# Reordering projections, normalisation and the logarithm step inside a chunk of a selective-scan layer with routed experts, one Trainium2 core

## The chip, the core and the metric

The kernel is one program on one core of a Trainium2 chip. The metric is the device time of the whole program in microseconds (us). Three runs of the kernel before took 687.52 to 689.11 us, with a median of 687.68 us.

## What is computed

The input x has 2 sequences of 2048 tokens with 128 features. The first layer is a selective state-space layer with a residual, the second sends every token to one of 8 small networks.

```python
x = x + attn(_layernorm(x))      # attn: the selective-scan layer below
xn = layer_norm(x, ln_g, ln_b)
u, z = split(xn @ in_proj_w)                         # 256 + 256 features
u = silu(depthwise_causal_conv(u, conv_w, conv_b))   # 4 taps
dt, Bm, Cm = split(u @ x_proj_w)                     # 8, 16, 16
delta = softplus(dt @ dt_proj_w + dt_proj_b)
h_t = exp(delta_t * A) * h_(t-1) + delta_t * Bm_t * u_t   # 256 features x 16 states
y_t = sum_n h_t * Cm_t
out = ((y + u * D) * silu(z)) @ out_proj_w ; return residual + out
x = x + ffn(_layernorm(x))       # ffn: argmax of x @ centroids.T picks one of 8 experts per token
```

## The kernel before, in words

`mamba_layer` cuts the 4096 tokens into 8 chunks of 512 columns (`CHUNKS`), numbered 0 to 7 below by `f`. The 256 features times 16 states of a chunk are 32 tiles (`K`) of 128 partitions by 512 columns, numbered by `k`; 4 tiles (`J`) make a group `gr`, and 8 groups a chunk. `expert_layer` follows behind a barrier and is not touched.

Each engine has its own instruction stream, written by hand, and the streams meet through semaphores. `walk` (L238) calls each engine's `body(f, ...)`: chunk 0 as straight code, chunks 1 to 5 as a hardware loop, chunks 6 and 7 as straight code. The flags `first`, `second` and `finish` say which work of other chunks a body takes along: the work for chunk f+2, for chunk f+1 and for chunk f-1.

- VectorE (L533) takes the tiles in pairs: two multiplies `mul` into the banks `dbu` (L489), two scans `scan` (L504). Tiles 0 to 3 of chunks 1 to 7 have no multiply here (GpSimd makes that product). Two `gate` instructions (L477) stand ahead of tiles 10 and 26. A scan waits for the decay of its tile from ScalarE, at tiles 0, 8, 16 and 24 for the states' sums that free the ring `h` of 16 tiles, and a group's first multiply waits for the group's spread of `w` by TensorE.
- TensorE (L920): `spread_w(f, gr)` (L818) copies the rows of `w` for a group over the partitions, into the bank `w_ps[gr % 2]`. `sum_states(f, pair)` (L829) sums the states of two groups, 8 matrix products, once GpSimd has multiplied them by C. For later chunks it runs `transpose_x` (L772), `project_u` (L782, the convolution as 4 products for each half), `project_z` (L791), `project_bc_dt` (L798) and `project_delta` (L810); the last one needs the 40 projected rows `bc` back from ScalarE. These five share the two banks `pa`. `project_out(f-1)` (L861) closes the chunk before.
- ScalarE (L727): `exp_tile` (L670) makes the decay of tile k, up to 8 tiles ahead of the scans (`DA_RING`). Between them stand `normalise` and `norm_out`, `bc_out` (L618, copies `bc` out of the bank `pa[1]`), the three steps of softplus (`softplus_parts`, `softplus_exps`, `softplus_logs`), the SiLU activations, `base_out` and `x1_out`. The functions Exp, Ln and SiLU are in different tables, and `to_exp`, `to_silu` and `softplus_logs` load them.
- GpSimd (L395): for every group a copy of the last column (`carry`, L406) and the multiply by C (`h`, L414), between them four steps of softplus (L364 to L375) and the product for tiles 0 to 3 of the next chunk (L383).
- SyncE issues the transfers that spread B, C, delta and w over the partitions.

In the last two chunks TensorE and ScalarE also turn the experts' weights (`turn`, `turned_out`) and, in chunk 7, score the tokens against the centroids: `score_step` m on TensorE transposes two blocks, `score_out_step` m on ScalarE copies them out, for m = 0 behind tile 4 of chunk 7.

## Time and profile before

| what | value |
|---|---|
| median of three runs | 687.68 us |
| time of the profiled execution | 687.83 us |
| its span, first to last instruction | 686.1 us |
| chunks 0 to 7 (first multiply to last scan) | 50.1 to 528.8 us |
| `expert_layer`, first to last instruction | 538.4 to 686.1 us |
| mean granted TensorE clock | 0.868 of full speed |

The profile is of one execution. A row of the timeline gives start, length, engine, line, operation, the tiles it writes and reads, how many like instructions are merged in it, and in brackets the engine's idle time before it and what ended that. A row for several fp32 matrix products counts two passes for each on TensorE. All rows are of the kernel before, with its line numbers.

### The profile page before, as it was taken

What the parts mean: (1) busy time and instruction counts of PE and PEld (TensorE: products, weight loads), DVE (VectorE), ACT (ScalarE), POOL (GpSimd) and SP (SyncE); (2) the same over time, 40 slices, a digit from 0 to 9 for tenths busy, and PEclk for the clock granted to TensorE, in tenths of its full rate; (3) what the DMA queues carried; (4) which work ended last, traced back from release to release, by engine and by line L of the source; (5) the groups of instructions that cost most, each with busy time, mean ns of one, the idle gap of its engine ahead of it and who ended that gap; (6) DMA issues with size and microseconds to landing.
All of it is one profiled execution on the core that took longest, in us unless ns stands there. A gap on an engine that the chain in (4) does not pass through costs nothing. (4 is left out here: it accounts for less than half of the span.)

```text
span 686.1 us, 8892 instructions
## 1 busy us (share of the span) xinstructions
PE 476.6 (69%) x1985; PEld 235.8 (34%) x1985; DVE 559.2 (82%) x950; ACT 376.2 (55%) x660; POOL 506.5 (74%) x289
## 2 busy tenths in 40 slices
PE   0886747795596679468747957585888523987874
PEld 0343211331132124113312411242343412987763
DVE  3369999699969969996998899999999692665553
ACT  1578934962667477358736754963562101655552
POOL 5504899589859976995997699799756444677774
PEclk9998967898889779898987988988899655999998
DMA  7083534503611460353146035714702398877760
GB/s 181 6 163 93 116 69 99 98 15 90 134 25 43 99 122 0 86 117 61 31 99 134 0 69 155 164 41 98 245 1 122 112 261 280 300 289 290 259 227 17
DMA packets 47308, 82.53 MB, mean 120 GB/s; under 512 B 9453, under 2 KB 18993, under 8 KB 47024
## 3 DMA queue, kind: packets, MB, share of 16 engines
q1 hardware_dynamic: 42752, 76.51, 41.9%
q0 software_dynamic: 2496, 4.76, 2.8%
q10 hardware_dynamic: 2032, 0.95, 0.6%
q8 instruction: 9, 0.15, 0.1%
q14 instruction: 19, 0.16, 0.1%
HBM read 31.46 MB, written 9.45 MB: 60 GB/s over the span
## 5 line engine op out<-in xcount | busy, mean ns | idle before, releaser
L414 POOL TENSOR_TENSOR h<-h,bc_rep 128x2048 f32<-128x2048 f32 x63 | 285.1, 4525 | 12.2 <-POOL carry L406 12.2
L504 DVE TENSOR_TENSOR_SCAN h<-da,carry,dbu 128x512 f32<-128x512 f32 x228 | 279.6, 1271 | 4.8 <-PE y_ps L844 3.4
L844 PE MATMUL y_ps<-h,gather 128*32 128x512 f32 x496 | 134.7, 693 | 50.0 <-POOL h L414 50.0
L489 DVE TENSOR_TENSOR dbu<-w_ps,bc_rep 128x512 f32<-128x512 f32 x228 | 146.2, 691 | 27.1 <-PE w_ps L826 27.1
L681 ACT ACTIVATE da<-delta_rep,a_rep 128x512 f32<-128x512 f32 x228 | 148.7, 711 | 4.0 <-DVE h L504 3.3
L826 PE MATMUL w_ps<-w,spread 128*128 (+1 forms) x114 | 63.5, 640 | 39.6 <-DVE h L504 23.7
L787 PE MATMUL pa<-xn_t,w_tap 128*128 (+1 forms) x128 | 73.3, 728 | 18.9 <-ACT ln_relu L633 18.0
L844 PEld LDWEIGHTS y_ps<-h,gather 128*32 128x32 f32 x496 | 29.7, 125 | 153.0 <-issue 88.2
L406 POOL COPY carry<-h 128x4 f32 (+1 forms) x63 | 11.9, 190 | 76.3 <-DVE h L504 76.3
L1204 POOL DMA_INDIRECT rows<-x_rows,id_in x39 | 38.2, 979 | 22.7 <-DMA x_rows<-x_ext 11.1
L1215 POOL DMA_INDIRECT out<-done_rows,id_out x39 | 39.7, 1018 | 17.8 <-DVE done_rows L1363 9.0
L787 PEld LDWEIGHTS pa<-xn_t,w_tap 128*128 128x128 f32 x128 | 29.3, 236 | 60.6 <-issue 59.3
L1481 PE MATMUL f_bank<-xhat_t,now 128*128 128x128 f32 x312 | 45.3, 291 | 1.3 <-ACT xhat_t L1398 1.3
L1342 DVE TENSOR_SCALAR xhat<-rows 128x128 f32<-128x128 f32 x39 | 14.5, 371 | 38.6 <-DMA rows<-x_rows,id_in 38.5
L1398 ACT ACTIVATE xhat_t<-f_bank,now 128x128 f32<-128x128 f32 x39 | 17.8, 458 | 47.7 <-PE f_bank L1470 47.3
L826 PEld LDWEIGHTS w_ps<-w,spread 128*128 128x128 f32 x114 | 19.7, 198 | 68.7 <-DVE h L504 28.7
L1492 PE MATMUL f_bank<-now,hidden_t 128*128 128x128 f32 x312 | 42.2, 279 | 0.0
L1481 PEld LDWEIGHTS f_bank<-xhat_t,now 128*128 128x128 f32 x312 | 40.3, 202 | 2.0 <-issue 1.9
L681 ACT ACTIVATE dbu<-delta_rep,a_rep 128x512 f32<-128x512 f32 x14 | 9.7, 692 | 56.1 <-DVE h L504 56.1
L1492 PEld LDWEIGHTS f_bank<-now,hidden_t 128*128 128x128 f32 x312 | 38.7, 195 | 0.0
L1414 ACT ACTIVATE hidden_t<-f_bank,now 128x128 f32<-128x128 f32 x78 | 24.4, 364 | 21.0 <-PE f_bank L1481 21.0
L383 POOL TENSOR_TENSOR ln_relu<-e,bc_rep 128x2048 f32<-128x2048 f32 x7 | 31.6, 4521 | 0.0
(198 smaller groups left out, 691.6 us busy)
## 6 DMA issues: line engine op xcount, KB each, us to landing
now<-record SPq DMA_DIRECT2D x39, 579.0 KB, 3.8
bc_rep<-bc_scratch SPq DMA_DIRECT2D x32, 512.0 KB, 10.3
delta_rep<-delta SPq DMA_DIRECT2D x256, 64.0 KB, 2.0
record<-w_turned SPq DMA_DIRECT2D x2, 2048.0 KB, 11.4
x_rows<-x_ext SPq DMA_DIRECT2D x4, 532.0 KB, 9.7
x_ext<-in_L_attn_x SPq DMA_DIRECT2D x4, 512.0 KB, 9.0
xn_t<-in_L_ffn_W SPq DMA_DIRECT2D x1, 2048.0 KB, 9.6
w_turned<-xn_t SPq DMA_DIRECT2D x1, 2048.0 KB, 14.2
```

The costliest lines, as they stand in the source:

```text
L383: g.tensor_tensor(dbu_pool, w_rep.unsqueeze(1).broadcast_to([P, J, C]), bc_rep[:, at(n % 2, 1), 0:J, :].rearrange("p o j t -> p (o j) t"), ...
L414: g.tensor_tensor(hk, hk, c_rep, ALU.mult).then_inc(hc_done, J)
L489: v.tensor_tensor(dbu[k % 2][:, :], w_ps[gr % 2][:, :], bc_rep[:, at(f % 2, 1), j, :].rearrange("p o t -> p (o t)"), ALU.mult).then_inc(mu ...
L504: v.tensor_tensor_scan(h[:, k % H_RING, :], da_bank[k][:, :] if on_pool(f, k) else da[:, k % DA_RING, :], dbu_pool[:, k, :] if on_pool(f, ...
L681: a.activation(da_bank[k][:, :] if on_pool(f, k) else da[:, k % DA_RING, :], delta_rep[:, gr, :], ACT.Exp, scale=a_rep[:, gr, j:j + 1]).th ...
L787: last = t.matmul(pa[half][:, :], w_tap[:, k, P * half:P * half + P], xn_t[:, xn_cols(n, k)], start=(k == 0), stop=(k == TAPS - 1))
L826: t.matmul(w_ps[gr % 2][:, :], spread[:, q, :], w[:, at(f % 2, 1), half, :].rearrange("p o t -> p (o t)"), start=True, stop=True).then_inc ...
L844: last = t.matmul(y_ps[half][DG * q:DG * q + DG, :], gather[:, :], h[:, k % H_RING, :], start=False, stop=(j == J - 1))
L1204: g.indirect_dma_start(out=rows[:, u, :], out_offset=None, in_=x_rows, in_offset=IndexOn(id_in[:, i:i + 1], 0)).then_inc(rows_in[u], 16)
L1215: g.indirect_dma_start(out=out, out_offset=IndexOn(id_out[:, i:i + 1], 0), in_=done_rows[:, i % RING, :], in_offset=None, bounds_check=T - ...
L1481: last = t.matmul(bk[2 + 2 * half + u % 2][:, P * c:P * c + P], now[:, u, W1_AT + f0:W1_AT + f0 + P], xhat_t[:, u % 2, :], start=True, sto ...
L1492: last = t.matmul(bk[6 + u % 2][:, 0:D], hidden_t[:, u % 2, P * c:P * c + P], now[:, u, W2_AT + D * c:W2_AT + D * c + D], start=(c == 0), ...
```

## The change

Work for later chunks is moved inside a chunk. `walk` gets a flag `third`, and the loop now covers chunks 1 to 4, chunk 5 being straight code.

- TensorE: at the head of chunk f the products `project_bc_dt(f+1)`, `transpose_x(f+2)` and `project_delta(f+1)` are gone. They stand in the last quarter of chunk f now, one chunk further ahead: `transpose_x(f+3)` behind the spread for group 7, `project_bc_dt(f+2)` and `project_delta(f+2)` behind the sum of pair 2. The head has the spreads 1 and 2, the sum of pair 3 of the chunk before and spread 3 in a row, then the convolution; spread 5 moves ahead of `project_z`.
- ScalarE: `softplus_parts(f+1)` goes from tile 11 to 5, `softplus_exps` from 13 to 9, `softplus_logs` from 18 to 15 with a load of the Exp table behind it; the SiLU step goes from 18 to 21 with its own two table loads. `normalise` moves from tile 5 to 25, `norm_out` from 8 to 29 (both for f+3) and `bc_out` from 4 to 30 (for f+2). `x1_out` moves from 28 to 24 and `base_out` from 26 to 27. Chunk 0 still does the old steps as well.
- VectorE, GpSimd and SyncE keep their orders.

The hunks that only add the argument `third` to three bodies are left out:

```diff
@@ -238,11 +238,12 @@
         def walk(eng, body):
 
 
-            body(0, first=True, second=True, finish=False)
-            with eng.Fori(1, CHUNKS - 2) as f:
-                body(f, first=True, second=True, finish=True)
-            body(CHUNKS - 2, first=False, second=True, finish=True)
-            body(CHUNKS - 1, first=False, second=False, finish=True)
+            body(0, third=True, first=True, second=True, finish=False)
+            with eng.Fori(1, CHUNKS - 3) as f:
+                body(f, third=True, first=True, second=True, finish=True)
+            body(CHUNKS - 3, third=False, first=True, second=True, finish=True)
+            body(CHUNKS - 2, third=False, first=False, second=True, finish=True)
+            body(CHUNKS - 1, third=False, first=False, second=False, finish=True)
 
         block = ctx.enter_context(nc.Block())
 
@@ -724,32 +725,39 @@
                 stage = w2_stage if n < E else w1_stage
                 a.activation(stage[:, n % E, :], pa[0][:, :], ACT.Identity).then_inc(wev_done, 1)
 
-            def body(f, first, second, finish):
+            def body(f, third, first, second, finish):
                 for k in range(K):
                     exp_tile(f, k)
-                    if first and k == 5:
+                    if not finish and k == 4:
+                        bc_out(f + 1)
+                    if not finish and k == 5:
                         normalise(f + 2)
-                    if second and k == 4:
-                        bc_out(f + 1)
-                    if first and k == 8:
+                    if not finish and k == 8:
                         norm_out(f + 2)
-                    if second and k == 11:
+                    if second and k == (5 if finish else 11):
                         softplus_parts(f + 1)
-                    if second and k == 13:
+                    if second and k == (9 if finish else 13):
                         softplus_exps(f + 1)
-                    if second and k == 18:
+                    if second and k == 15:
                         softplus_logs(f + 1)
-                    if k == 26:
+                        to_exp()
+                    if finish and k == 24:
+                        x1_out(f - 1)
+                    if third and k == 25:
+                        normalise(f + 3)
+                    if k == 27:
                         base_out(f)
-                    if finish and k == 28:
-                        x1_out(f - 1)
-                    if first and k == 18:
+                    if third and k == 29:
+                        norm_out(f + 3)
+                    if first and k == 30:
+                        bc_out(f + 2)
+                    if first and k == 21:
                         to_silu()
                         silu_u(f + 2, 0)
                         silu_u(f + 2, 1)
                         silu_z(f + 2, 0)
                         silu_z(f + 2, 1)
-                    if second and k == 18:
+                    if first and k == 21:
                         to_exp()
                     if not first:
                         for gr in range(G):
@@ -917,26 +925,36 @@
                     last = t.transpose(pa[0][:, P * c:P * c + P], stage[:, n % E, P * c:P * c + P], ident[:, :])
                 last.then_inc(wtr_done, 1)
 
-            def body(f, first, second, finish):
+            def body(f, third, first, second, finish):
                 for gr in range(G):
-                    if gr + 1 < G and not (finish and second and gr == 1):
+                    if not finish:
+                        if gr + 1 < G:
+                            spread_w(f, gr + 1)
+                        if gr == 0:
+                            project_bc_dt(f + 1)
+                            transpose_x(f + 2)
+                            project_delta(f + 1, True)
+                    elif gr == 0:
+                        spread_w(f, 1)
+                        spread_w(f, 2)
+                        sum_states(f - 1, 3)
+                    elif gr == 1:
+                        spread_w(f, 3)
+                    elif 3 <= gr < 7 and gr != 4:
                         spread_w(f, gr + 1)
-                    if second and gr == 0:
-                        project_bc_dt(f + 1)
-                        if finish:
-                            spread_w(f, 2)
-                            sum_states(f - 1, 3)
-                        if first:
-                            transpose_x(f + 2)
-                        project_delta(f + 1, first)
-                    if finish and not second and gr == 1:
-                        sum_states(f - 1, 3)
                     if first and gr in (1, 2):
                         project_u(f + 2, gr - 1)
                     if gr >= 3 and gr % 2:
                         sum_states(f, (gr - 3) // 2)
+                    if finish and gr == 3:
+                        spread_w(f, 5)
                     if first and gr == 3:
                         project_z(f + 2)
+                    if third and gr == 6:
+                        transpose_x(f + 3)
+                    if first and gr == 7:
+                        project_bc_dt(f + 2)
+                        project_delta(f + 2, third)
                     if finish and gr == 4:
                         if first:
                             pe.wait_ge(zg_done, 2 * f + 6)
```

Where the rows stand on the engines (the names are those of the diff; `pa<-u,w_xproj` is `project_bc_dt`, `pa<-bc,w_dt` `project_delta`, `pa<-xn_t,w_tap` `project_u`, `pa<-ident,xh` `transpose_x`):

TensorE in the loop, before: from the transpose for chunk f+2 to the spread for group 3.

```order
L779 MATMUL pa<-ident,xh 128x128 x4
L815 MATMUL pa<-bc,w_dt 128x512 x2
L787 ISA
L787 MATMUL pa<-xn_t,w_tap 128x512
L787 ISA
L787 MATMUL pa<-xn_t,w_tap 128x512
L787 ISA
L787 MATMUL pa<-xn_t,w_tap 128x512
L787 ISA
L787 MATMUL pa<-xn_t,w_tap 128x512
L825 REGISTER_ALU
L826 MATMUL w_ps<-w,spread 128x512
```

The same place after the change: from the spread for group 1 of the chunk to the convolution.

```order
L834 MATMUL w_ps<-w,spread 128x512
L831 ISA
L834 MATMUL w_ps<-w,spread 128x512
L847 ISA
L852 MATMUL y_ps<-h,gather 32x512 x8
L833 REGISTER_ALU
L834 MATMUL w_ps<-w,spread 128x512
L791 REGISTER_ALU
L793 ISA
L795 ISA
L795 MATMUL pa<-xn_t,w_tap 128x512
```

Spread 3, the last row of the first piece, stood behind the first half of the convolution; it stands ahead of it now, directly behind the sum of pair 3.

TensorE at the end of chunk 0 after the change, from the spread for group 7 (before, the sum `y_ps<-h` was the chunk's last row there).

```order
L834 MATMUL w_ps<-w,spread 128x512
L787 MATMUL pa<-ident,xh 128x128 x4
L845 MATMUL y_ps<-u,diag_d 128x512
L852 MATMUL y_ps<-h,gather 32x512 x8
L813 MATMUL pa<-u,w_xproj 128x512 x2
L823 MATMUL pa<-bc,w_dt 128x512 x2
```

ScalarE at the same place after the change, from the SiLU activation to the end of chunk 0 (each `da` row is an exponential tile; before, the chunk ended with five of them in a row).

```order
L616 ACTIVATE zg<-pa 128x512 x2
L603 ACT_TABLE_LOAD
L682 ACTIVATE da<-delta_rep,a_rep 128x512 x4
L590 ACTIVATE xh<-x_ext,shift_n,scale_n 128x128 x4
L682 ACTIVATE da<-delta_rep,a_rep 128x512 x2
L661 ACTIVATE base<-x_ext,shift_b,scale_b 128x128 x4
L682 ACTIVATE da<-delta_rep,a_rep 128x512 x2
L596 ACTIVATE xn_t<-pa,b_col,g_col 128x512
L682 ACTIVATE da<-delta_rep,a_rep 128x512
L624 ACTIVATE bc<-pa 128x512
L682 ACTIVATE da<-delta_rep,a_rep 128x512
```

The copy of `bc` reads what `project_bc_dt` wrote, and the exponential of tile 31 now stands behind it.

TensorE at the start of chunk 7, before: from the spread for group 1.

```order
L826 MATMUL w_ps<-w,spread 128x512
L903 MATMUL pa<-ident,x_ext 128x128 x2
L895 MATMUL pa<-small_t,w 128x8 x2
L903 MATMUL pa<-ident,x_ext 128x128 x2
L895 MATMUL pa<-small_t,w 128x8 x2
L903 MATMUL pa<-ident,x_ext 128x128 x2
L826 MATMUL w_ps<-w,spread 128x512
L844 MATMUL y_ps<-h,gather 32x512 x8
```

And after the change.

```order
L834 MATMUL w_ps<-w,spread 128x512 x2
L852 MATMUL y_ps<-h,gather 32x512 x8
L911 MATMUL pa<-ident,x_ext 128x128 x2
L903 MATMUL pa<-small_t,w 128x8 x2
L911 MATMUL pa<-ident,x_ext 128x128 x2
L903 MATMUL pa<-small_t,w 128x8 x2
L911 MATMUL pa<-ident,x_ext 128x128 x2
```

The first transpose for the scores (`pa<-ident,x_ext`) stood ahead of the sum of chunk 6's pair 3 and stands behind it now.

## Rows read from the trace of the kernel before

**Rows 1.** The page's part 1: busy time of each engine, share of the span.

```profile
PE 476.6 (69%) x1985; PEld 235.8 (34%) x1985; DVE 559.2 (82%) x950; ACT 376.2 (55%) x660; POOL 506.5 (74%) x289
```

**Rows 2.** Groups on VectorE and ScalarE: busy us, mean ns | idle before, releasers.

```profile
L504 DVE TENSOR_TENSOR_SCAN h<-da,carry,dbu 128x512 f32<-128x512 f32 x228 | 279.6, 1271 | 4.8 <-PE y_ps L844 3.4 <-ACT da L681 1.3
L489 DVE TENSOR_TENSOR dbu<-w_ps,bc_rep 128x512 f32<-128x512 f32 x228 | 146.2, 691 | 27.1 <-PE w_ps L826 27.1
L681 ACT ACTIVATE dbu<-delta_rep,a_rep 128x512 f32<-128x512 f32 x14 | 9.7, 692 | 56.1 <-DVE h L504 56.1
```

**Rows 3.** Timeline of VectorE: first scan of chunks 1, 2, 6, 7, and the last chunk's end.

```profile
107.42 1.27 DVE L504 TENSOR_TENSOR_SCAN h<-w_ps,carry,ln_relu 128x512 f32<-128x512 f32 x1
...
170.51 1.27 DVE L504 TENSOR_TENSOR_SCAN h<-w_ps,carry,ln_relu 128x512 f32<-128x512 f32 x1
...
416.59 1.27 DVE L504 TENSOR_TENSOR_SCAN h<-w_ps,carry,ln_relu 128x512 f32<-128x512 f32 x1
...
472.01 1.28 DVE L504 TENSOR_TENSOR_SCAN h<-w_ps,carry,ln_relu 128x512 f32<-128x512 f32 x1
...
528.76 1.63 DVE L549 TENSOR_TENSOR h<-h,bc_rep 128x512 f32<-128x512 f32 x2
```

**Rows 4.** Timeline of VectorE in chunk 2: tile 4, the gate, and two waits.

```profile
175.21 1.29 DVE L489 TENSOR_TENSOR dbu<-w_ps,bc_rep 128x512 f32<-128x512 f32 x2
...
185.82 0.68 DVE L477 TENSOR_TENSOR yg<-y_ps,zg 128x512 f32<-128x512 f32 x1
...
187.60 2.46 DVE L504 TENSOR_TENSOR_SCAN h<-da,carry,dbu 128x512 f32<-128x512 f32 x2
195.55 1.30 DVE L489 TENSOR_TENSOR dbu<-w_ps,bc_rep 128x512 f32<-128x512 f32 x2 [5.49 <-PE w_ps L826]
...
204.46 2.45 DVE L504 TENSOR_TENSOR_SCAN h<-da,carry,dbu 128x512 f32<-128x512 f32 x2 [0.54 <-PE y_ps L844]
```

**Rows 5.** Timeline of TensorE in chunk 2: convolution's first half, then spread 3, second half.

```profile
188.32 6.33 PE L787 MATMUL pa<-xn_t,w_tap 128*128 x8 [3.35 <-ACT ln_relu L633]
194.49 1.02 PE L826 MATMUL w_ps<-w,spread 128*128 x2
195.35 3.60 PE L787 MATMUL pa<-xn_t,w_tap 128*128 x8
```

**Rows 6.** Timeline of GpSimd: groups 2 and 5 of chunk 0, group 2 of chunk 2.

```profile
71.67 0.19 POOL L406 COPY carry<-h 128x4 f32<-128x4 f32 x1 [2.17 <-DVE h L504]
...
95.88 4.50 POOL L414 TENSOR_TENSOR h<-h,bc_rep 128x2048 f32<-128x2048 f32 x1 [0.17 <-POOL carry L406]
...
190.22 0.19 POOL L406 COPY carry<-h 128x4 f32 x1 [2.79 <-DVE h L504]
```

**Rows 7.** Timeline of TensorE: sum of pair 2 in chunks 0 and 2, project_bc_dt in chunk 3.

```profile
100.44 5.83 PE L844 MATMUL y_ps<-h,gather 128*32 128x512 f32 x16 [7.97 <-POOL h L414]
...
224.58 5.20 PE L844 MATMUL y_ps<-h,gather 128*32 128x512 f32 x16 [7.36 <-POOL h L414]
...
231.07 1.88 PE L805 MATMUL pa<-u,w_xproj 128*128 x4
```

**Rows 8.** Windows: stretch, TensorE busy (instructions), granted clock, DMA share, GB/s.

```profile
224.50:227.00 2.50, 2.42 (x6) 0.50 0.46 104
```

**Rows 9.** Timeline of the prelude: project_bc_dt on TensorE, then bc_out on ScalarE.

```profile
28.75 1.98 PE L805 MATMUL pa<-u,w_xproj 128*128 128x512 f32 x4 [0.78 <-ACT u L608]
...
30.77 0.60 ACT L623 ACTIVATE bc<-pa 128x512 f32<-128x512 f32 x1 [0.77 <-PE pa L805]
```

**Rows 10.** Timeline of ScalarE in chunk 2: the Ln table's load and the logarithm behind it.

```profile
194.65 1.28 ACT L647 ACT_TABLE_LOAD   x1
195.94 1.06 ACT L651 ACTIVATE ln_relu<-e 128x1024 f32<-128x1024 f32 x1
```

**Rows 11.** Timeline around chunks 6 and 7: sum of pair 3, first score transpose, GpSimd's group 7.

```profile
423.10 4.93 PE L844 MATMUL y_ps<-h,gather 128*32 128x512 f32 x16 [0.45 <-POOL h L414]
...
470.84 0.38 PE L903 MATMUL pa<-ident,x_ext 128*128 128x128 f32 x2
...
474.89 4.53 POOL L414 TENSOR_TENSOR h<-h,bc_rep 128x2048 f32<-128x2048 f32 x1 [0.17 <-POOL carry L406]
```

More of the change, by code:

```diff
@@ L531, in _, with body @@
             dve.wait_ge(arep_ready, 1)
-            def body(f, first, second, finish):
+            def body(f, third, first, second, finish):
                 for k in range(0, K, 2):
@@ L725, in turned_out, with body @@
                 a.activation(stage[:, n % E, :], pa[0][:, :], ACT.Identity).then_inc(wev_done, 1)
-            def body(f, first, second, finish):
+            def body(f, third, first, second, finish):
                 for k in range(K):
                     exp_tile(f, k)
-                    if first and k == 5:
+                    if not finish and k == 4:
+                        bc_out(f + 1)
+                    if not finish and k == 5:
                         normalise(f + 2)
-                    if second and k == 4:
-                        bc_out(f + 1)
-                    if first and k == 8:
+                    if not finish and k == 8:
                         norm_out(f + 2)
-                    if second and k == 11:
+                    if second and k == (5 if finish else 11):
                         softplus_parts(f + 1)
-                    if second and k == 13:
+                    if second and k == (9 if finish else 13):
                         softplus_exps(f + 1)
-                    if second and k == 18:
+                    if second and k == 15:
                         softplus_logs(f + 1)
-                    if k == 26:
-                        base_out(f)
-                    if finish and k == 28:
-                        x1_out(f - 1)
-                    if first and k == 18:
+                        to_exp()
[4 more added lines that the diff above has]
+                    if k == 27:
+                        base_out(f)
+                    if third and k == 29:
[3 more added lines that the diff above has]
+                    if first and k == 21:
                         to_silu()
@@ L918, in turn, with body @@
                 last.then_inc(wtr_done, 1)
-            def body(f, first, second, finish):
+            def body(f, third, first, second, finish):
                 for gr in range(G):
-                    if gr + 1 < G and not (finish and second and gr == 1):
-                        spread_w(f, gr + 1)
-                    if second and gr == 0:
-                        project_bc_dt(f + 1)
-                        if finish:
-                            spread_w(f, 2)
-                            sum_states(f - 1, 3)
-                        if first:
-                            transpose_x(f + 2)
-                        project_delta(f + 1, first)
-                    if finish and not second and gr == 1:
-                        sum_states(f - 1, 3)
+                    if not finish:
[12 more added lines that the diff above has]
+                    elif 3 <= gr < 7 and gr != 4:
+                        spread_w(f, gr + 1)
                     if first and gr in (1, 2):
```

## The prediction, made before the changed kernel was run

> **What bounds the kernel now.** I read the busy shares first. VectorE is the busiest engine at 82% [rows 1]; from the other 18% one has to find the idle time inside the chunks. The groups by line show it: the first multiply of a group waited 27.1 us in all for the spread of w by TensorE, in 5 places, and the scans hardly at all [rows 2]. The timeline of VectorE then gives the length of a chunk, from its first scan to the next chunk's [rows 3]: chunk 1 takes 170.51 - 107.42 = 63.09 us, chunks 2 to 5 together 416.59 - 170.51 = 246.08 us (61.52 each), chunk 6 472.01 - 416.59 = 55.42 us, chunk 7 56.75 us. Chunk 6 has no wait at all, so 55.42 us is what VectorE's own work takes. The extra 6.1 us of a middle chunk are two rows of chunk 2 [rows 4]: a wait of 5.49 us ahead of tile 12 for spread 3, and 0.54 us ahead of tile 16 for a sum of states.
>
> Why spread 3 is late is in TensorE's rows [rows 5]. It stands behind the convolution's first half, which began at 188.32, when ScalarE had freed the banks, and took 6.33 us. VectorE had been ready for tile 12 at 190.06 (the scans at 187.60 take 2.46 us).
>
> **Positions in a chunk.** All below is counted from a chunk's first scan. Four scans take 4.70 us (170.51 to 175.21), so one takes 1.18; three pairs take 185.82 - 175.21 = 10.61 us, so one pair takes 3.54; a gate takes 0.59 [rows 3, 4]. Without waits tile 12's multiply is due at 19.45, tile 16's first scan at 27.7, tile 31's scan at 55.42 - 1.18 = 54.24.
>
> **Removed: the wait at tile 12.** Spread 3 now follows spread 2 (due when scan 3 has ended, 4.7) and the sum of pair 3 (4.93 us in chunk 6 [rows 11]). GpSimd's last group of the chunk before starts when scan 31 has ended and takes 4.53 us [rows 11] with a copy ahead of it, so it ends about 5.1 us into the chunk, with spread 2 until 5.9; the sum ends at about 10.9 and spread 3 at 12, 7 us ahead of its need. The convolution follows at once, since `softplus_parts` stands at tile 5: its two halves at 3.60 us each [rows 5] end near 19.2. Spread 4 (1.02), the product that opens the sum (as long) and its 16 passes (3.60, as a half of the convolution) end near 24.8, ahead of 27.7. So the 0.54 us go too. Both waits gone would bring every middle chunk to 55.42 us.
>
> **Added: a wait at tile 31.** ScalarE works in order, and `bc_out` now stands between the exponentials of tiles 30 and 31. It waits for `project_bc_dt`, that for TensorE's sum of pair 2, that for GpSimd's group 5. None of these hurry:
> - GpSimd starts group 2 at 190.22 - 170.51 = 19.71 [rows 3, 6], when scan 11 has ended. From there to the end of group 5 it works without a break in chunk 0: 95.88 + 4.50 - 71.67 = 28.71 us [rows 6]. The logarithm at tile 15 doesn't hold it up: behind scan 3, at 4.9, ScalarE has 14 rows of at most 0.69 us, four of 1.06 and a load of 1.28 [rows 2, 10], to 20.1, and GpSimd is at group 2 until 24.6. Group 5 ends at 48.4.
> - The sum of pair 2 follows 0.06 us later and takes 5.20 us after an idle 7.36 [rows 7]; the same idle time stands ahead of it after the change. It ends at 53.7.
> - `project_bc_dt` takes 1.88 us [rows 7], to 55.6. `bc_out` starts 0.04 us behind it and takes 0.60 [rows 9], the exponential of tile 31 0.69 [rows 2], to 56.9. Rows back to back overlap by about 0.1 us, so I take 56.8.
> - Tile 31's scan was due at 54.24. It waits about **2.6 us**, and the chunk becomes 58.0 us. Bounds for this wait: 2.2 us if each overlap counts, 3.3 us with chunk 0's longer sum below.
>
> Chunks 1 to 5 carry this wait, and chunk 0: there group 5 ends at 100.38, the sum takes 5.83 us [rows 6, 7], so tile 31's scan starts near 109.4 instead of 107.42 - 1.18 = 106.24, **3.2 us** late. What follows is not late: the exponentials 0 to 3 of the next chunk still precede their scans, and spread 1 follows `project_delta` about 1 us into the chunk, due at 4.7. GpSimd gets its last group when the late scan ends, and is ahead of where it was.
>
> **Moved on ScalarE.** One table load more per chunk, the six chunks 0 to 5: the row of a load is 1.28 us, and the logarithm starts 1.29 us after it [rows 10]. I cost it at nothing. Its cover is ScalarE's idle time: ahead of tiles 1 and 2 alone it waited 56.1 us for scans, 14 times [rows 2], and it runs up to 8 tiles ahead. If the cover were gone it would be 6 x 1.28 = 7.7 us. The Trainium skill speaks against this part: "ScalarE: Activation LUTs", section "What ACT_TABLE_LOAD costs", puts a switch of sets at about 2.66 us, load and drain together, and the page advises to batch functions of a set; by that, on the path, the six loads would be an estimated 16 us. The trace shows the same 1.28 us load, but neither a drain behind it nor a path that runs through it.
>
> **The last two chunks.** Chunk 6 has no `bc_out` and keeps 55.42 us. Chunk 7 pays for the new head. The first score transposes stood ahead of the sum of chunk 6's pair 3 (at 470.84, before the chunk began) and stand behind it now. ScalarE copies their result out behind tile 4, ahead of the exponential of tile 5. GpSimd's last group ends at 474.89 + 4.53 - 472.01 = 7.41 [rows 3, 11], the sum takes 4.93, the transposes 0.38, the copy about 0.3 (half the columns of the 0.60 in rows 9), the exponential 0.69: 13.7. Tile 5's scan was due at 4.70 + 3.54 - 1.18 = 7.06, so it waits about **6.7 us**. The 56.75 - 55.42 = 1.3 us that chunk 7 took over chunk 6 are small waits later in it, which vanish behind the new one. Net 6.7 - 1.3 = 5.4 us.
>
> **The sum.** Chunk 0 +3.2; chunk 1 58.0 - 63.09 = -5.1; chunks 2 to 5 4 x 58.0 - 246.08 = -14.1; chunk 6 nothing; chunk 7 +5.4. Together -10.6 us. `expert_layer` follows a barrier and stays. From the profiled execution's 687.83 us this gives 677.2 us; that execution is 0.15 us above the median of 687.68, so against the median it is 677.1. I say **677.2 us**, 1.5% faster. About 0.3% (2.1 us) is what a measurement of this kernel can tell from no change.
>
> **Rivals.**
> 1. *Tile 31 does not wait.* The projection's result would be there by 54.2, because the sum or GpSimd is sooner than its rows say. Then chunks 0 to 5 gain everything: -7.7 (chunk 1) - 24.4 (2 to 5) + 5.4 = -26.7, 661.1 us. Against it: GpSimd's chain has no break that could be saved.
> 2. *Chunk 7 does not pay*: the scores' copy finds its transposes in time. Then chunk 7 falls to chunk 6's 55.42 us: 677.2 - 6.7 = 670.5 us. Against it stands the order on TensorE, for it only that the sum of pair 3 might come earlier.
> 3. *The convolution becomes the late one.* Both halves at 6.33 instead of 3.60 us [rows 5] put the end of pair 0's sum at 30.2, 2.5 us behind tile 16's scan, in chunks 1 to 5: up to 12.5 us, 689.7 us. One half at 6.33 still fits. For it: the first half did run so; against it: it came after an idle 3.35 us, which is gone.
> 4. *TensorE's clock stays low over the sum and the projection* (slower). The granted clock was at 0.50, that is 1.2 GHz, in the first 2.5 us of the sum after its idle time: 6 passes in 2.42 us [rows 8]. If it does not rise before `bc_out` is fed, 16 passes take 6.45 us and the projection 3.76, 3.1 us more per chunk, six times: 18.8 us, 696.0 us. It decides from 1.8 us of extra lateness per chunk (10.6 / 6). Against it: the whole sum took 5.20 us in chunk 2, so the clock rose within it.
> 5. *The table loads reach the path*, as an exponential that its scan waits for: 677.2 + 7.7 = 684.9 us by this trace's row. It is what the page of the Trainium skill named above warns of; by its figure it would be an estimated 693 us.
>
> That the change would not do what it says is no rival: the orders show each move.
>
> **How the numbers follow.** Forecast 0.67, rival 1 0.06, rival 2 0.11, rival 3 0.07, rival 4 0.05, rival 5 0.04. The forecast's own bounds are 2.2 to 3.3 us for six waits and 4.5 to 8 us for chunk 7, so 673 to 682. The range takes in rivals 2 and 5: **668 to 685.5 us**, leaving out rivals 1, 4 and most of 3, 0.18. Faster by over 0.3% is the forecast and rivals 1, 2 and 5: 0.88. Rival 3 lies across the line: 0.05 within 0.3%, 0.02 beyond. With rival 4 slower is 0.07.
>
> **What would show it.** Right: no wait for `w_ps` ahead of tile 12; one of about 2.6 us ahead of tile 31's scan in chunks 0 to 5, with ScalarE idle for `project_bc_dt` ahead of `bc_out`; one of about 6.7 us ahead of tile 5 in chunk 7; middle chunks of 58 us. Wrong: waits ahead of tile 16 for sums, a middle chunk of 55.4 us, or GpSimd ending group 5 later than 48.4.

## The result, and the profile after

The changed kernel takes 682.84 us (median of four runs, 681.37 to 683.58); the kernel before took 687.6 us beside it. The ratio is 0.9925, with a 95% interval of 0.9902 to 0.9949: faster by 0.75%, 4.8 us, where 10.4 us were forecast. It came again with later runs: 682.79 us (681.37 to 684.35), ratio 0.9935 [0.9913, 0.9958]. The profiled execution of the first set took 681.37 us, 6.5 us less than the profiled one of before; that of the later set 684.35 us.

The page's busy shares and groups, of the kernel after. They answer to [rows 1, 2].

```profile
PE 476.8 (70%) x1985; PEld 233.8 (34%) x1985; DVE 559.0 (82%) x950; ACT 385.4 (57%) x666; POOL 506.1 (74%) x289
...
L505 DVE TENSOR_TENSOR_SCAN h<-da,carry,dbu 128x512 f32<-128x512 f32 x228 | 280.0, 1270 | 26.3 <-ACT da L682 25.2
...
L490 DVE TENSOR_TENSOR dbu<-w_ps,bc_rep 128x512 f32<-128x512 f32 x228 | 145.9, 689 | 0.0
...
L624 ACT ACTIVATE bc<-pa 128x512 f32<-128x512 f32 x8 | 4.8, 594 | 88.0 <-PE pa L813 88.0
```

The busy times have hardly moved. The 27.1 us for which the multiplies waited for `w_ps` are gone, and 25.2 us have come up ahead of the scans, for the decay that ScalarE makes. The last row says why that is late: ahead of its 8 copies `bc_out` ScalarE stood idle for 88.0 us, for `project_bc_dt`. The kernel traded one wait for another nearly as long.

The timeline of the kernel after shows how it comes about: the chain at the end of chunk 3, where the wait is shortest, then chunk 4, where it is longest (TensorE, ScalarE and VectorE rows in order of time). The last four rows are the same chain behind the sum in chunk 5, which is straight code where chunks 3 and 4 are turns of the loop.

```profile
275.61 4.92 PE L852 MATMUL y_ps<-h,gather 128*32 128x512 f32 x16 [7.63 <-POOL h L415]
280.47 1.99 PE L813 MATMUL pa<-u,w_xproj 128*128 x4
282.62 0.60 ACT L624 ACTIVATE bc<-pa 128x512 f32<-128x512 f32 x1 [13.97 <-PE pa L813]
284.06 1.28 DVE L505 TENSOR_TENSOR_SCAN h<-da,carry,dbu 128x512 f32<-128x512 f32 x1 [2.62 <-ACT da L682]
...
333.80 6.54 PE L852 MATMUL y_ps<-h,gather 128*32 128x512 f32 x16 [7.65 <-POOL h L415]
340.27 1.98 PE L813 MATMUL pa<-u,w_xproj 128*128 x4
342.43 0.60 ACT L624 ACTIVATE bc<-pa 128x512 f32<-128x512 f32 x1 [15.61 <-PE pa L813]
342.92 0.71 ACT L682 ACTIVATE da<-delta_rep,a_rep 128x512 f32<-128x512 f32 x1
343.86 1.28 DVE L505 TENSOR_TENSOR_SCAN h<-da,carry,dbu 128x512 f32<-128x512 f32 x1 [4.26 <-ACT da L682]
...
399.15 1.98 PE L813 MATMUL pa<-u,w_xproj 128*128 128x512 f32 x4
401.17 0.60 ACT L624 ACTIVATE bc<-pa 128x512 f32<-128x512 f32 x1 [15.76 <-PE pa L813]
401.66 0.71 ACT L682 ACTIVATE da<-delta_rep,a_rep 128x512 f32<-128x512 f32 x1
402.41 1.28 DVE L505 TENSOR_TENSOR_SCAN h<-da,carry,dbu 128x512 f32<-128x512 f32 x1 [3.00 <-ACT da L682]
```

The first two rows are TensorE's: the sum of pair 2, then `project_bc_dt`. Each row begins within 0.3 us of the end of the one above (in chunk 3 an exponential like chunk 4's lies between the last two). Chunk 4's wait is 1.64 us longer than chunk 3's, and its sum 1.62 us. The windows (stretch, TensorE busy with its instructions, granted clock, DMA share, GB/s) of the same sums say what the difference is:

```profile
275.50:278.00 2.50, 2.39 (x6) 0.50 0.45 103
278.00:281.00 3.00, 3.00 (x14) 0.96 0.42 96
...
333.80:336.40 2.60, 2.60 (x8) 0.50 0.44 101
336.40:340.40 4.00, 4.00 (x13) 0.59 0.44 101
```

Both start at 0.50, that is 1.2 GHz, behind more than 7 us in which TensorE idled. One is raised to 2.4 GHz in the middle, the other only near its end. The six waits at tile 31 are 2.86, 3.05, 2.76, 2.62, 4.26 and 3.00 us, 18.55 in all.

The start of chunk 7, timeline of the kernel after; the first two rows answer to [rows 11].

```profile
466.19 5.21 PE L852 MATMUL y_ps<-h,gather 128*32 128x512 f32 x16 [0.23 <-POOL h L415]
471.33 0.44 PE L911 MATMUL pa<-ident,x_ext 128*128 128x128 f32 x2
...
472.83 1.28 DVE L505 TENSOR_TENSOR_SCAN h<-da,carry,dbu 128x512 f32<-128x512 f32 x1 [6.63 <-ACT da L682]
```

Tile 5 waits 6.63 us behind that sum, the transposes and ScalarE's copy of them. Two more waits for sums follow, 0.82 us at tile 16 and 0.24 at tile 24. VectorE's chunks 1 to 7 take 58.59, 58.30, 58.16, 59.81, 58.55, 55.42 and 63.45 us, with first scans at 110.20 and 168.79, for the 107.42 and 170.51 of [rows 3].

### The profile page after: what moved, and what is told of

Its sections match the earlier page's. It is cut to its first block and busy times, and to the rows that moved or that the text cites. A ratio compares the mean times of both kernels' runs of the same rounds, so it can differ in the third digit from the quotient of the medians.

```text
span 679.6 us, 8682 instructions
## 1 busy us (share of the span) xinstructions
PE 476.8 (70%) x1985; PEld 233.8 (34%) x1985; DVE 559.0 (82%) x950; ACT 385.4 (57%) x666; POOL 506.1 (74%) x289
## 5 line engine op out<-in xcount | busy, mean ns | idle before, releaser
L505 DVE TENSOR_TENSOR_SCAN h<-da,carry,dbu 128x512 f32<-128x512 f32 x228 | 280.0, 1270 | 26.3 <-ACT da L682 25.2
L852 PE MATMUL y_ps<-h,gather 128*32 128x512 f32 x496 | 137.6, 706 | 48.3 <-POOL h L415 48.3
L834 PE MATMUL w_ps<-w,spread 128*128 128x512 f32 (+1 forms) x114 | 71.2, 712 | 46.5 <-DVE h L505 28.9
L795 PE MATMUL pa<-xn_t,w_tap 128*128 (+1 forms) x128 | 58.2, 607 | 2.4 <-ACT ln_relu L634 1.5
L624 ACT ACTIVATE bc<-pa 128x512 f32<-128x512 f32 x8 | 4.8, 594 | 88.0 <-PE pa L813 88.0
L795 PEld LDWEIGHTS pa<-xn_t,w_tap 128*128 128x128 f32 x128 | 24.7, 195 | 33.8 <-issue 32.4
## 6 DMA issues: line engine op xcount, KB each, us to landing
record<-w_turned SPq DMA_DIRECT2D x2, 2048.0 KB, 11.3
```

What stands on the lines that cost most here:

```text
L505: v.tensor_tensor_scan(h[:, k % H_RING, :], da_bank[k][:, :] if on_pool(f, k) else da[:, k % DA_RING, :], dbu_pool[:, k, :] if on_pool(f, ...
L795: last = t.matmul(pa[half][:, :], w_tap[:, k, P * half:P * half + P], xn_t[:, xn_cols(n, k)], start=(k == 0), stop=(k == TAPS - 1))
L834: t.matmul(w_ps[gr % 2][:, :], spread[:, q, :], w[:, at(f % 2, 1), half, :].rearrange("p o t -> p (o t)"), start=True, stop=True).then_inc ...
L852: last = t.matmul(y_ps[half][DG * q:DG * q + DG, :], gather[:, :], h[:, k % H_RING, :], start=False, stop=(j == J - 1))
```

## The experiments

**1. The order at tile 31.** `bc_out` goes out of the chunk's last quarter to behind tile 1 of the next one, and `project_delta` with it; the projection stays.

```diff
-                    if not finish and k == 4:
+                    if second and k == (1 if finish else 4):
                         bc_out(f + 1)
...
-                    if first and k == 30:
-                        bc_out(f + 2)
...
                         spread_w(f, 1)
+                        if second:
+                            project_delta(f + 1, first)
                         spread_w(f, 2)
...
                         project_bc_dt(f + 2)
-                        project_delta(f + 2, third)
```

> Theory (the six waits at tile 31, 18.6 us together in the profile of the change, stand on the path and nothing else is late behind them): with the copy of bc behind tile 1 of the next chunk and project_delta behind spread 1 there, no wait at tile 31, middle chunks of 55.5 us, 682.8 - 18.6 = 664 us. Rival (the projection is late for the next chunk as well, the wait only moves to tiles 2 to 8): at most 5 us gained, 678 us or more, with waits of 2 us or more per chunk near its head.

Measured: 665.95 us (663.98 to 667.68), ratio 0.9686 [0.9641, 0.9731]. No scan waits at tile 31 any more, and the median is 16.9 us lower, for the 18.55 us of waits. New waits stand against it in the profile: 1.09 and 0.83 us at tile 8 of chunks 3 and 6, for sums of pair 3 that took 6.56 and 6.46 us at a granted clock of 0.55 and 0.56, and 9.78 us in chunk 7 where there were 7.69. The wait was the order's: `bc` is not needed before the next chunk, and stood ahead of an exponential that is.

**2. The same copy one place later**, behind the exponential of tile 31:

```diff
-                    if first and k == 30:
+                    if first and k == 31:
                         bc_out(f + 2)
```

> The changed kernel with bc_out behind the exponential of tile 31 in ScalarE's order, in place of ahead of it, nothing else. Theory (the wait at tile 31 is bc_out's place in the order, its end is set by the projection): tile 31 no longer waits; bc_out still ends at the same time, about 1.5 us behind the chunk's last scan, and the next chunk's first exponentials stand behind it: the wait goes to tile 0 of the next chunk and is shorter by a scan (1.18 us) in each of six chunks, about 7 us in all: 676 us. Rival (the wait is not from this order): 18.5 us of waits stay at tile 31, 682.8 us; other rival (they disappear): 664 us.

Measured: 679.25 us (677.24 to 681.86), ratio 0.9893 [0.9868, 0.9919]; 682.79 us was the changed kernel's median beside it. The timeline at the start of chunks 4 and 5:

```profile
283.01 1.28 DVE L505 TENSOR_TENSOR_SCAN h<-w_ps,carry,ln_relu 128x512 f32<-128x512 f32 x1 [2.46 <-POOL carry L407]
...
340.55 1.28 DVE L505 TENSOR_TENSOR_SCAN h<-w_ps,carry,ln_relu 128x512 f32<-128x512 f32 x1 [2.00 <-ACT w_ps L682]
```

The wait went to tile 0, as expected, but the six sum to 13.55 us, so only 5.0 us were saved of the 7 expected, and 3.5 us in the median. The name `carry` in the first row's brackets is not the cause: by the program the scan needs a copy of the chunk before, long done. The two rows differ in the code that they come from. In chunks 1 to 4, the hardware loop, the first scan started 0.48 to 0.51 us behind the end of tile 0's exponential, and the trace has VectorE's own register instructions in that time (at 166.54, 166.65 and 166.74 to 166.94 us in chunk 2, the exponential's end at 166.51 and the scan at 166.99). In chunks 5 and 6, straight code, it started 0.03 us behind it.

**3. The clock of the sum.** Seven unused products are put ahead of the sum of pair 2 in chunks 0 to 5, so that TensorE is not idle before it.

```diff
+                for i in range(fill):
+                    t.matmul(pa[0][:, :], ident[:, :], win[:, :], start=True, stop=True)
                 pe.wait_ge(hc_done, K * f + 8 * pair + 8)
...
+                        if first and gr == 7:
+                            if third:
+                                pe.wait_ge(xn_ready, f + 4)
+                            sum_states(f, 2, fill=7)
```

> The change with seven products more per chunk (chunks 0 to 5) that fill TensorE's idle time ahead of the sum of pair 2; their result is not used. Theory (the granted clock of 0.50 at the start of that sum is on the path): its 16 passes take 3.6 us instead of 4.9 to 6.5, the six sums 21.8 instead of 33.1 us, so 682.8 - 11.3 = 671.5 us, waits at tile 31 of about 1.2 us, and a smaller spread between runs. Rival (the sum's length comes from GpSimd and VectorE working on the same memory, not from the clock): the sums stay above 4.9 us and the time at 682 us or above.

Measured: 673.97 us (672.89 to 676.38), ratio 0.9813 [0.9769, 0.9858]. The timeline of TensorE and VectorE in chunk 1, and the window of that sum:

```profile
150.41 6.17 PE L848 MATMUL pa<-win,ident 128*128 128x512 f32 x14
156.93 3.63 PE L854 MATMUL y_ps<-h,gather 128*32 128x512 f32 x16 [0.35 <-POOL h L415]
...
164.08 1.28 DVE L505 TENSOR_TENSOR_SCAN h<-da,carry,dbu 128x512 f32<-128x512 f32 x1 [1.38 <-ACT da L682]
```

```profile
156.90:160.50 3.60, 3.57 (x17) 1.00 0.44 100
```

With useless work ahead of it the sum takes 3.63 us in every chunk, and the wait falls to 0.96 to 1.38 us in five chunks. The exception is chunk 3 with 3.73: there the products began 1.7 us later in the chunk than in chunk 1, took 7.28 us for 6.17, and held the sum back. 8.9 of the expected 11.3 us came; that wait, and chunk 7 with 65.4 us for 63.45, stand against the rest. The sum's clock is on the path. The Trainium skill, "TensorE: Matmul & The Clock Gate", section "Part 1: The HAM clock gate (the "warmup" mystery)", says that "the default state is throttled, and activity releases the throttle"; this window agrees, at 1.00 against the 0.50 after idling.

**4. The head of chunk 7.** The first score steps stand ahead of spread 2 and the sum again, as before the change.

```diff
                         spread_w(f, 1)
+                        if not second:
+                            for m in scored_in(f, 0):
+                                score_step(m)
                         spread_w(f, 2)
...
-                        for m in scored_in(f, gr):
+                        for m in scored_in(f, gr) if gr else ():
```

> Theory (chunk 7 loses its time because the score transposes stand behind the sum of chunk 6's pair 3): with the three score steps ahead of spread 2, as before the change, the waits at tiles 5, 16 and 24 (6.63 + 0.82 + 0.24 us) go and some 1.1 us at tiles 8 and 9 come back: 682.8 - 6.6 = 676 us, tile 31 unchanged. Rival (the score steps cost the same wherever they stand, as the sum of pair 3 is late then): 681 us or more, with a wait of some 5 us at tile 8.

Measured: 679.67 us (678.41 to 679.76), ratio 0.9888 [0.985, 0.9927]. The wait at tile 5 is gone, but 3.2 us were saved of the 6.6 expected. The 7.69 us of waits in chunk 7 became 4.68, more than the 1.1 expected: 1.11 us at tile 9, 1.71 at tile 16 and 1.86 at tile 24, the last two for sums. The cause of the 6.63 us is confirmed, its price was not all to be had.

**5. Both moves.** Experiments 1 and 4 together:

> Both edits above together. Theory: they add up, 682.8 - 18.6 - 6.6 = 658 us, and chunks 0 to 7 have under 2 us of waits in all. Rival (GpSimd, busy without a break from group 2 on, becomes the bound once VectorE waits less): chunks of 57 us or more, 667 us or more, with waits for sums of states ahead of tiles 0 or 8.

Measured: 661.16 us (660.44 to 661.88), ratio 0.9622 [0.9585, 0.966]. This is the fastest version, 3.8% ahead of the kernel before. Its page:

```profile
L505 DVE TENSOR_TENSOR_SCAN h<-da,carry,dbu 128x512 f32<-128x512 f32 x228 | 278.5, 1263 | 6.7 <-PE y_ps L850 5.4 <-ACT da L682 1.2
...
L490 DVE TENSOR_TENSOR dbu<-w_ps,bc_rep 128x512 f32<-128x512 f32 x228 | 145.1, 682 | 0.0
```

Of all waits of the scans 6.7 us are left, 5.4 of them for sums; 4.97 us stand in chunk 7.

**6. ScalarE's visits joined.** The logarithm and SiLU stand at tile 18 in one visit, in the changed kernel.

```diff
-                    if second and k == 15:
+                    if second and k == 18:
                         softplus_logs(f + 1)
-                        to_exp()
...
-                    if first and k == 21:
+                    if first and k == 18:
                         to_silu()
```

> The changed kernel with the logarithm and SiLU again in one visit, both at tile 18, so that the logarithm's own load of tables and the one back to the exponential's are gone: one part of the change undone alone, six loads of 1.28 us fewer. Theory (the loads lie in ScalarE's idle time): the logarithms are done about 22.5 us into the chunk, ahead of GpSimd's group 2 at 24.6, and the exponentials behind the visit are still ahead of their scans; nothing changes, within 0.3% of the changed kernel, 681 to 684 us, waits ahead of tile 31 as in it (sum near 18.5 us). Rival (the loads were on the path): up to 7.7 us faster, 675 us. A second rival: the longer single visit makes an exponential late, a new wait of 1 to 3 us ahead of tiles 19 to 22 in chunks 0 to 5, 690 us or more.

Measured: 682.82 us (682.15 to 684.09), ratio 0.994 [0.9919, 0.9961], against 682.79 us of the changed kernel in the same set. The time did not change, though the waits at tile 31 came to 19.98 us in its profile, for 18.55 and 19.07 in the two of the changed kernel. So the logarithm's own visit, one of the three parts that the change is named for, does nothing that can be told for the time. The Trainium skill, "ScalarE: Activation LUTs", section "What ACT_TABLE_LOAD costs", puts a switch at about 2.66 us with its drain; here the load takes 1.28 us, the next function starts right behind it [rows 10], and six loads fewer were worth nothing: in the profile of the changed kernel ScalarE idles 13.4 us or more ahead of `bc_out` in each of the six chunks (88.0 us in all, above).

**7. One move alone.** In the kernel before only spread 3 goes ahead of the convolution; projections, norm and visits stay.

```diff
-                    if gr + 1 < G and not (finish and second and gr == 1):
+                    if gr + 1 < G and not (finish and second and gr in (1, 2)):
                         spread_w(f, gr + 1)
+                    if finish and second and gr == 1:
+                        spread_w(f, 3)
```

> The kernel before, with one thing moved: spread 3 ahead of the convolution's first half in chunks 1 to 5; ScalarE's visit, the projections and the norm stay where they were. Theory (what is late is the convolution, and whatever stands behind it is): the wait for w_ps ahead of tile 12 goes, and the sum of pair 0, still behind spread 4 and the convolution's first half, keeps tile 16 waiting by about 5.6 us in place of 0.54; some 0.4 us less per chunk, five times: about 685 us, no change that can be told. Rival (the spread alone was late): all 27.1 us go, 660 us.

Measured: 677.86 us (676.59 to 680.31), ratio 0.9875 [0.985, 0.99]: more than the whole change, and neither theory. It is more only in the sum: chunks 1 to 5 take 298.6 us together here, 309.2 in the kernel before and 293.4 in the changed one, which loses its lead again in chunk 0 (59.0 us for 56.0) and chunk 7 (63.45 for 55.5). The wait did move to tile 16, but it is 2.2 to 3.3 us there, not 5.6. TensorE in chunks 1 and 2 of this kernel (timeline, then windows of the convolution's start, with the stretch ahead of it in chunk 2):

```profile
126.04 7.13 PE L787 MATMUL pa<-xn_t,w_tap 128*128 x16 [2.51 <-ACT ln_relu L633]
...
186.52 8.71 PE L787 MATMUL pa<-xn_t,w_tap 128*128 x16 [2.50 <-ACT ln_relu L633]
```

```profile
126.00:130.00 4.00, 3.96 (x9) 1.00 0.70 134
...
184.00:186.50 2.50, 0.02 (x1) 0.96 1.07 204
186.50:190.00 3.50, 3.48 (x5) 0.54 0.43 86
```

And the kernel before at the same place in chunk 2:

```profile
184.90:188.30 3.40, 0.07 (x1) 0.78 1.06 213
188.30:194.40 6.10, 6.08 (x8) 0.56 0.42 81
```

In the kernel before the convolution's first half ran at 0.56 and took 6.33 us [rows 5]. With spread 3 moved, TensorE idles less ahead of it, 2.5 us for 3.35, and in chunks 1, 3 and 5 the whole convolution runs at 1.00, both halves in 7.13 us. In chunks 2 and 4 it starts at the low clock behind the same 2.5 us, so the length of the idle time does not settle it alone. Those two chunks take 61.69 and 61.60 us, the others 57.8 to 59.6.

**8. The clock of the convolution.** The kernel before, its order untouched, with unused products ahead of the convolution. With 14 of them:

```diff
+                    if first and finish and gr == 1:
+                        pe.wait_ge(mul_done, muls(f, 2 * J))
+                        for i in range(14):
+                            t.matmul(w_ps[1][:, :], spread[:, 3, :],
+                                     w[:, at(f % 2, 1), 0, :].rearrange("p o t -> p (o t)"), start=True, stop=True)
                     if first and gr in (1, 2):
                         project_u(f + 2, gr - 1)
```

> The kernel before, its order unchanged, with 14 unused products (a spread again, into the bank that spread 3 will take) in TensorE's idle 3.4 us ahead of the convolution's first half, chunks 1 to 5; nothing of the result hangs on them. Theory (about half of the wait that the change removed is the clock: the first half of the convolution ran at a granted clock of 0.50 for 6.3 to 6.6 us behind that idle time and needs 3.6 at full clock): the wait ahead of tile 12 falls from 5.3 to 5.8 us to about 2.7 in each of five chunks, tile 16's 0.54 stays, 13.7 us in all: 674 us. Rival (the wait is the place in the order alone, and the clock is no part of it): 27.1 us of waits stay, 687 us or, with the products in the way, more.

Measured: 721.25 us (720.46 to 722.77), ratio 1.0509 [1.0486, 1.0531]. A product here takes 0.87 us, 14 take 12.2, and the wait at tile 12 grew to 11 us. That was a wrong size, and the time says nothing on the clock; the convolution's first half took 3.60 us behind them. With `range(4)`:

> As before_conv_busy with 4 unused products in place of 14: one took 0.87 us (14 in 12.18), so the 14 filled far more than the idle 3.4 us and held the convolution back by about 9 us; four take 3.5 us. Theory (about half of the wait that the change removed is the clock): the convolution's first half takes 3.60 us, as it did behind the 14, in place of 6.3 to 6.6; the wait ahead of tile 12 falls to about 2.8 us in chunks 1 to 5; 13 us less than before: 674 us. Rival (the clock gives nothing, the place alone counts): 687 us.

Measured: 675.84 us (672.84 to 676.55), ratio 0.9839 [0.9817, 0.9862]. The timeline in chunk 1:

```profile
122.16 3.60 PE L937 MATMUL w_ps<-w,spread 128*128 x8
125.69 3.70 PE L787 MATMUL pa<-xn_t,w_tap 128*128 x8
...
130.29 1.30 DVE L489 TENSOR_TENSOR dbu<-w_ps,bc_rep 128x512 f32<-128x512 f32 x2 [2.57 <-PE w_ps L826]
139.20 2.45 DVE L504 TENSOR_TENSOR_SCAN h<-da,carry,dbu 128x512 f32<-128x512 f32 x2 [0.54 <-PE y_ps L844]
```

The first half takes 3.70 us and the five waits at tile 12 fall to 2.57, 2.87, 2.70, 2.36 and 2.87 us, 13.4 in place of 27.1. So half of the wait that the change removed was TensorE's clock, and the other half the place in the order. Four products whose result nobody reads win more than the change, though not in chunks 1 to 5, which take 296.1 us for its 293.4: it is behind by 3.0 us in chunk 0 and 4.8 us in chunk 7.

**9. Both at once.** Experiment 7 with unused products ahead of the convolution, 10 and then 3, into the bank `y_ps[0]`:

```diff
                         spread_w(f, 3)
+                        if first:
+                            pe.wait_ge(yg_done, 2 * f - 1)
+                            for i in range(10):
+                                t.matmul(y_ps[0][:, :], ident[:, :], win[:, :], start=True, stop=True)
```

> The kernel before with spread 3 ahead of the convolution, as in the earlier run of that one move, and 10 unused products (ident by win, into the bank that the sum of pair 0 will open) in TensorE's idle 2.5 us ahead of the convolution in chunks 1 to 5. In the earlier run chunks 1, 3 and 5 took 59.6, 58.0 and 57.8 us and chunks 2 and 4 61.7 and 61.6, where the convolution took 8.71 us in place of 7.13. Theory (that is the clock at the convolution's start): it takes 7.1 us in all five chunks, chunks 2 and 4 fall to 57.9 us, 7.5 us less: 670 us. Rival (chunks 2 and 4 are late for another reason): 678 us. What neither removes is the wait of about 2.2 us ahead of tile 16.

> As spread3_busy with 3 unused products in place of 10, 2.6 us at 0.87 each, the length of the idle time. Theory (the convolution's 8.71 us in chunks 2 and 4 were the clock at its start): 7.1 us or less in all five chunks, chunks 2 and 4 fall from 61.6 to 57.9 us: 670 us. Rival (another reason): 678 us.

Measured: 705.14 us (702.56 to 706.62), ratio 1.0263 [1.0239, 1.0288], with 10, again far too many, and 683.21 us (680.55 to 685.7), ratio 0.9951 [0.9933, 0.9968], with 3. With 3 the convolution takes 7.13 us in all five chunks, as the theory has it. But chunks 2 and 4 fell only to 60.6 and 60.1 us: they still wait 1.3 and 0.7 us at tile 8 for a sum, and tile 16 waits 2.7 us in all five. Chunks 3 and 5 rose from 58.0 and 57.8 us to 59.6 and 59.2: the convolution began 1.5 and 1.4 us later in them than in experiment 7. The five together took 299.0 us for 298.6. And chunk 7, which the edit does not touch, took 63.9 us where it took 55.5 in experiment 7. The forecast missed. What sets the clock in chunk 7 stays open (below).

**10. The changed kernel once more.**

> The changed kernel once more, unedited, as the others' companion and a second profiled execution. Theory (the waits at tile 31 hang on the clock that TensorE is granted in the sum of pair 2, now on the path): a median of 681 to 684 us, and single waits at tile 31 that differ from those of the first profile by up to 1.6 us, each as much as its sum differs (4.9 to 6.5 us). Rival (the waits are set by the order alone): all six within 0.1 us of the first profile's 2.86, 3.05, 2.76, 2.62, 4.26, 3.00.

Measured: 682.79 us, as said above. The timeline of the second profiled execution, 684.35 us:

```profile
275.50 6.61 PE L852 MATMUL y_ps<-h,gather 128*32 128x512 f32 x16 [7.67 <-POOL h L415]
...
285.62 1.28 DVE L505 TENSOR_TENSOR_SCAN h<-da,carry,dbu 128x512 f32<-128x512 f32 x1 [4.34 <-ACT da L682]
...
491.47 4.45 PE L852 MATMUL y_ps<-h,gather 128*32 128x512 f32 x16
...
496.13 2.45 DVE L505 TENSOR_TENSOR_SCAN h<-da,carry,dbu 128x512 f32<-128x512 f32 x2 [2.47 <-PE y_ps L852]
...
512.25 2.45 DVE L505 TENSOR_TENSOR_SCAN h<-da,carry,dbu 128x512 f32<-128x512 f32 x2 [1.86 <-PE y_ps L852]
```

The slow sum moved from chunk 4 to chunk 3 (6.61 us for 4.92, the wait 4.34 for 2.62), and the six waits sum to 19.07 us. In chunk 7 the two late waits are 2.47 and 1.86 us, where the first execution had 0.82 and 0.24: its sum of pair 0 took 3.63 us, this one 4.45. Ahead of it TensorE's clock was granted at 0.50 to 493.2 us of this execution, and to 489.9 of the first. Chunk 7 took 66.49 us for 63.45, and that is nearly all of the 3 us by which the two executions differ.

## Why the prediction was right or wrong

- **What bounds the kernel now, and the removed wait: right in place, half told.** No wait is left at tile 12 or 16 in chunks 1 to 5, and the convolution is in time. But the prediction read the wait as one of order alone. Experiment 8 shows that half of it was the clock of the convolution's first half, whose 6.33 us stood in [rows 5].
- **Added, a wait at tile 31: right mechanism, sized too small. This is the step that failed first.** The whole chain came as written, in each of the six chunks. The sum has 16.2 us for it; it is 18.55 in the first profile and 19.07 in the second. Tile 31's scan was to start 56.8 us into chunks 1 to 5; it started at 57.40, 57.10, 56.97, 58.61 and 57.35, 3.4 us late in all. Two terms hold most of that:
  - The length of the sum. The prediction took 5.20 us, from chunk 2, for all middle chunks. In the kernel before that was a fair row, with 5.15 to 5.32 us in chunks 1 to 5. After the change the sum takes 4.92 to 6.54 us there, with the moment at which its clock rises. That is 1.55 us net, 1.34 of it in chunk 4.
  - The steps between engines. The prediction took them at 0.04 us and less, from a row of the prelude, which is straight code. In chunks 0 and 5, straight code too, they are that: 0.04 us from `project_bc_dt` to `bc_out`, and 0.03 from the exponential to tile 31's scan. In chunks 1 to 4, the hardware loop, they are 0.17 and 0.23 us, and the trace has register instructions between the wait and the work. The four chunks lose 1.3 us by it.

  The projection took 1.99 us for 1.88. The end of group 5 came as forecast, at 48.41 to 48.49 us for 48.4, by luck: group 2 began at about 20.06 instead of 19.71, and the work from there took 28.4 us instead of 28.7. Rival 4, the low clock through the sum, was priced as all or nothing in six chunks; it came nearly whole in one chunk of each execution, for the sum alone.
- **The last two chunks: the second step that failed.** Tile 5 waits 6.63 us for 6.7 forecast. But "small waits later in it, which vanish behind the new one" did not vanish: chunk 7 took 63.45 us in the first profile and 66.49 in the second, for 62.1 forecast. These sums stand behind the score steps on TensorE and not behind the wait at tile 5. The 6.63 us itself came out of two errors that cancel: the sum began 7.16 us into the chunk instead of 7.41, and took 5.20 us instead of 4.93.
- **VectorE's own time: right.** A chunk without its wait took 55.54 us in place of 55.42, 0.6 us over five, but that belongs to tile 31. Rows back to back overlap by 0.1 us, and the wait in the brackets counts from the end of the row before, while the forecast's 2.6 us counts from the start that was due.
- **Moved on ScalarE: right.** The loads cost nothing (experiment 6).
- **The sum.** For the first profile 2.35 (tile 31), 0.6 and 1.3 us (chunk 7) make 4.25 us, and 681.37 less 677.2 is 4.2. The median lies another 1.5 us above that execution; the second profile shows in chunk 7 and at tile 31 where executions differ. The measured 682.84 us lies in the stated range by luck: the forecast's own bounds, 673 to 682, do not hold it, and the range was widened for rivals 2 and 5, neither of which came (chunk 7 paid, the loads did not reach the path).

So the time went where the prediction said it would go; the gain is a small difference of two large terms (about 30 us of waits taken away, some 25 given back), and the 4.25 us by which the prediction put the second term too low, a sixth of those 25, took 4 of the 10 us.

## What to carry to other kernels

When a step is moved out of a wait, price the chain that will feed it at its new place at the slowest row that the trace has of each link, the steps between engines from the same kind of code (loop or straight), and put the copy that reads it behind everything that is due sooner. Before reordering, ask of a late producer whether it ran at the low clock: if so, a few unused products in its idle time, as long as that time and no longer, test the cause. They may win as much as a new order (experiment 8), or nothing (experiment 9).

## What the runs showed of the hardware that was not expected

- A step from one engine to the next took 0.03 to 0.04 us in straight code and 0.17 to 0.5 us in the hardware loop of the same kernel, with register instructions in between (experiment 2 and tile 31).
- The granted clock decides waits of single microseconds all over this kernel: the same sum took 3.63 us at 1.00 and up to 6.61 us when it was granted 0.54 on the mean. An edit that moves no row of chunk 7 can change the clock there: from its start to 490 us it was 0.64 in experiment 9 and 1.00 in experiment 7.
- An idle time of 2.5 us ahead of the convolution was followed by 1.00 in three chunks and by 0.54 in two (experiment 7). What sets this apart was not tried; what TensorE did earlier may have a part in it.
